# Lower tiles of A transposed by the DMA crossbar as 16-bit planes instead of by TensorE, in a graph kernel on one core

## The chip, the cores and the metric

The kernel runs on one core of one Trainium2 chip. The metric is the device time of one execution in microseconds (us). The profiler's record of one execution is called the trace, and its summary the page. Engines: PE is TensorE (PEld its weight loads), DVE is VectorE, ACT is ScalarE, POOL is GpSimd, SP is SyncE, which here only issues DMA transfers.

## The reference, cut to what matters

```python
h = jnp.maximum(_layernorm(x), 0.0)                # x: 8 x 1024 x 512
z_l, z_g, v = h @ W_lang.T, h @ W_grav.T, h @ W_V.T
zn = z_l / norm(z_l)
A_l = jnp.maximum(zn @ zn.T, 0.0) * not_eye        # 1024 x 1024 for each batch
A_g = jnp.exp(-d2(z_g) / (2 * sigma**2)) * not_eye # d2: squared distances
K_l, K_g = (A * adj / rowsum(A * adj) for A in (A_l, A_g))
K = w_l * K_l + (1 - w_l) * K_g
out = x + (K @ v) @ W_O.T
```

Both A are symmetric before they are multiplied by `adj`, the same 1024 x 1024 matrix for all 8 batches.

## The kernel before, in words

Eight batches run one after the other, seven by one schedule (`last` is False) and the last by another, which the change leaves as it is. Rows and columns are cut into T = 8 tiles of 128. L is the language matrix and G the gravity matrix. Every float32 matrix that goes into a product is split in a high and a low float16 half, and a product is three float16 passes.

A batch of the first seven has two stages on TensorE. The first computes the diagonal of the Gram matrices (`diag`), the values (`v`), rows of norms (`row`), and the 20 pieces of the upper triangle above the diagonal (`off`, in order of rows), which go into the SBUF tile `tri`, in float32. The second stage has steps s = 0 to 8. Step s computes two pieces of the next batch's z (`z_next`, 12 matmuls of 512 columns each) and, from step 1, `aggregate(s - 1)`: the product of K row s - 1 with v, 24 matmuls of 512 columns (L1077).

K row i is made so. Its upper part stands in row i of `tri`. Its lower part is column i of `tri` transposed: TensorE does it (`raws`, L920), one float32 transpose for each 128 x 128 tile, i tiles for L and i for G, into one of three PSUM banks. VectorE's `mask` multiplies lower part (L777, from PSUM) and upper part (L782, from SBUF) with the row of `adj` and sums them; after the mask of G four small instructions (L788 to L791) give the weights `wr`. ScalarE scales L (`scale_language`, L644), VectorE adds G (`combine`, L796), ScalarE rounds to float16 (`high_row`, L640), VectorE makes the rest (`low_row`, L801), and SP issues two crossbar transposes (`transposes`, L413), one for each half, into `KT`, from which TensorE takes them. At the end VectorE adds the product to x (L906) and SP stores it.

Rows 0 and 1 are masked in the first stage (after `off` pieces named in `MASK_AT`), row s + 2 in step s. Each engine runs its instructions in the order written; what lies between engines are semaphores. In step s, VectorE takes: `low_row(s)`, low of z piece 2s, mask L of row s + 2, low of z piece 2s + 1, mask G, `combine(s + 2)`, then the addition for row s - 1. ScalarE takes: `high_row(s)`, high of the two z pieces (L525), `scale_language(s + 2)`. The z pieces and the `off` pieces share a ring of four PSUM banks, so a z piece waits for the low of the piece four before. All row products of the first seven batches use one bank (`kv_bank`).

`adjm` holds two rows of `adj`. SP loads row i + 2 (L391) when `wr` of row i is ready, since row i + 2 takes the place of row i; GpSimd then clears its diagonal tile (`clear_diagonal`, L500), and the mask waits for that. SP's order in step s is: store of row s - 2, the two transposes of K row s, the load of x for row s, the load of `adj` row s + 4.

Of the kernel before, what the change touches and what calls it, by code (L numbers as in the profile page):

```python
# [30 lines left out]
I32 = mybir.dt.int32  # L31
ALU = mybir.AluOpType
# [3 lines left out]
P = 128  # L36
# [7 lines left out]
L, G = 0, 1  # L44
# [4 lines left out]
def gnn_kernel(nc, x, adj, w_lang, w_grav, w_v, w_o, gate_logit, log_sigma, out):  # L49
# [6 lines left out]
    ROW_AT = [sum(T - r for r in range(i)) for i in range(T + 1)]  # L56
# [71 lines left out]
    MASK_AT = {5: (0, L), 7: (0, G), 9: (1, L), 11: (1, G)}  # L128
    SCALE_AT = {8: 0, 12: 1}
# [10 lines left out]
    with ExitStack() as ctx:  # L140
# [9 lines left out]
        colT_bank = kv_bank  # L150

# [9 lines left out]
        tri = sb("tri", [P, 2, ROW_AT[T] * P])  # L161
# [77 lines left out]
        corner_done, exp_ready = sem("corner_done"), sem("exp_ready")  # L239
        raw_full, raw_masked = sem("raw_full"), sem("raw_masked")  # L240
# [19 lines left out]
        def adj_turn(b, i):  # L260

            return (b * T + i) % AB, (b * T + i) // AB + 1

# [49 lines left out]
        def product_bank(i, last):  # L313

            return raw_bank[2] if last and i % 2 == 1 else kv_bank

        def tri_at(m, i, j, n):

            at = (ROW_AT[i] + j - i) * P
            return tri[:, m, at:at + n * P]  # L320
# [29 lines left out]
        def _(sp):  # L350
# [47 lines left out]
            def batch(b, last):  # L398
# [24 lines left out]

                for i in range(AB, 2 * AB):
                    load_adj(b, i)
                lag = KN if last else 2
                for s in range(T + lag):

                    if s >= lag:
                        store(b, s - lag)  # L430
# [3 lines left out]
                    if s < T:  # L434
                        transposes(s)
                    if s >= lag:
# [12 lines left out]
        def _(pool):  # L449
# [55 lines left out]

            def batch(b, last):
# [6 lines left out]
                for i in range(AB, T if last else T + AB):  # L513
                    clear_diagonal(b, i)
# [7 lines left out]
        def _(act):  # L522
# [55 lines left out]
            def batch(b, last):  # L578
# [10 lines left out]
                for kind, k in order(last)[DG:]:  # L589
# [19 lines left out]
                    if kind == "off" and ends_row(k):  # L609
                        exp_row(b, off_pieces[k][1])  # L610
                    if kind == "off" and k in SCALE_AT:
# [6 lines left out]
                for s in range(T + 1):  # L618

                    if s < T and not last:  # L620
                        if s > 0:
                            high_row(b, last, s)
# [3 lines left out]
                    for k in z_behind(s):  # L626
                        if not last:
                            high("z", b + 1, k, where["z", k][0])
                    if s + ahead < T:
                        scale_language(b, s + ahead)  # L630

            def high_row(b, last, i):
# [7 lines left out]
                nc.scalar.activation(kn_of[i % 2][:, HI, :], masked(L, i), ACT.Copy).then_inc(k_hi, 1)  # L640

# [20 lines left out]
        def _(dve):  # L662
# [100 lines left out]
            def mask(b, i, m, last):  # L763
# [8 lines left out]
                scalar, op = ((0.0, ALU.max), (1.0, ALU.min))[m]  # L772
                for piece, (pm, pi, j, n) in enumerate(raw_pieces):
                    if (pm, pi) == (m, i):

                        dve.wait_ge(raw_full, nth(RAW, b, piece))
# [347 lines left out]
```

## Time and profile before

| | |
|---|---|
| time, median of 3 runs | 1312.18 us (1312.12 to 1313.78) |
| profiled execution, its own time | 1311.93 us |
| its span, first to last instruction | 1310.2 us |
| TensorE busy | 98% of the span |
| VectorE, ScalarE, GpSimd busy | 61%, 33%, 12% |
| TensorE clock granted | 1.0 throughout |
| busy share of the DMA queue that SP feeds | 41.6% |

The span leaves out 1.7 us at both ends, which the execution's own time has. A busy share is a mean over the whole span; a batch of the first seven lasts 158.5 us and its stages differ. Rows of a timeline give the start from the span's beginning and the duration; consecutive instructions overlap by some 0.1 us, so what one costs in a row of them is the distance between two starts. Times inside a batch are told here for batch 1, whose second stage lies from 304.5 to 393.2 us.

### The profile page before, as it was taken

How to read it: one execution, taken by the hardware profiler on the slowest of the kernel's cores; microseconds unless marked ns; L12 is line 12 of the kernel's file. 1: busy time of each engine (PE TensorE's matmuls, PEld its weight loads, DVE VectorE, ACT ScalarE, POOL GpSimd, SP SyncE). 2: the span in 40 equal slices, each digit the busy share in tenths (PEclk: the TensorE clock that was granted, in tenths of full speed). 3: DMA queues.
4: the chain of work that ended last, by engine and by line, in shares of the span. 5: the costliest groups of instructions: out<-in, count | busy, mean ns of one | idle time of the engine just before them, and what ended most of it. 6: DMA issues, size and time to landing. Idle time of an engine off the chain costs nothing.

```text
span 1310.2 us, 20390 instructions
## 1 busy us (share of the span) xinstructions
PE 1290.2 (98%) x7995; PEld 709.1 (54%) x7995; DVE 802.4 (61%) x2134; ACT 431.5 (33%) x703; POOL 160.6 (12%) x409
## 2 busy tenths in 40 slices
PE   7999999999999999999999999999999999999998
PEld 4465554655546555555556465564554655546554
DVE  5456774467735676366862677536775367743685
ACT  4334331343214332152331533215332253322231
POOL 4112010210002101030000300112010120100000
PEclk9999999999999999999999999999999999999999
DMA  6015265334644345442554415534264243651147
GB/s 241 1 34 110 67 155 127 90 81 94 154 106 114 65 109 133 113 113 49 136 136 115 97 49 135 139 97 97 57 158 124 82 99 79 145 129 33 49 105 185
DMA packets 233599, 137.65 MB, mean 105 GB/s; under 512 B 198688, under 2 KB 198688, under 8 KB 233504
## 3 DMA queue, kind: packets, MB, share of 16 engines
q1 hardware_dynamic: 233504, 136.36, 41.6%
q8 instruction: 63, 1.03, 0.3%
q14 instruction: 32, 0.26, 0.1%
HBM read 71.30 MB, written 16.78 MB: 67 GB/s over the span
## 4 chain that ended last, share of the span: by engine, by line
PE 85%; DVE 6%; ACT 3%; POOL 2%; issue 2%; DMA 1%; POOLq 0%; SPq 0%; DVEq 0%
PE bank L933 57%; PE bank L1077 23%; PE bank L920 4%; DVE v L676 1%; ACT KT L530 1%; DVE stats L690 1%; POOL ln L476 1%; PE bank L979 1%; DVE kn L682 1%; ACT v L525 1%; DVE mask_g L811 1%; POOL ln L479 0%; ACT tri L585 0%; DMA tri<-in_L_gnn_W_O_dram 0%; POOL ln L478 0%
## 5 line engine op out<-in xcount | busy, mean ns | idle before, releaser
L933 PE MATMUL bank<-zT 128*128 128x128 f16 (+3 forms) x3456 | 381.2, 272 | 0.0
L933 PE MATMUL bank<-hT,W 128*128 128x512 f16 x1536 | 349.1, 379 | 0.0
L933 PEld LDWEIGHTS bank<-zT 128*128 128x128 f16 x3456 | 258.5, 98 | 119.9
L1077 PE MATMUL bank<-v,KT 128*128 128x512 f16 x1152 | 256.1, 379 | 0.0
L933 PEld LDWEIGHTS bank<-hT,W 128*128 128x128 f16 x1536 | 150.0, 98 | 168.5 <-issue 0.6
L1077 PEld LDWEIGHTS bank<-v,KT 128*128 128x128 f16 x1152 | 112.7, 98 | 128.9 <-issue 0.2
L933 PE MATMUL bank<-W,hT 128*128 128x512 f16 x768 | 170.4, 379 | 3.8 <-ACT rows L604 3.8
L525 ACT ACTIVATE zT<-bank 128x512 f16<-128x512 f32 x128 | 75.2, 593 | 293.3 <-PE bank L933 293.3
L676 DVE TENSOR_TENSOR zT<-bank,zT 128x512 f16<-128x512 f32 x128 | 88.2, 689 | 123.3 <-ACT zT L525 123.2
L839 DVE SCALAR_TENSOR_TENSOR tri<-bank,col,rows 128x512 f32<-128x512 f32 (+3 forms) x160 | 93.6, 589 | 78.2 <-PE bank L933 77.0
L500 POOL TENSOR_SCALAR_AFFINE_SELECT adjm<-adjm 128x128 f32<-128x128 f32 x64 | 49.8, 779 | 721.7 <-DMA adjm<-in_adj_dram 721.7
L644 ACT ACTIVATE mask_l<-mask_l,wr 128x1024 f32<-128x1024 f32 x64 | 73.5, 1148 | 169.3 <-DVE wr L791 169.3
L933 PEld LDWEIGHTS bank<-W,hT 128*128 128x128 f16 x768 | 73.5, 98 | 88.7 <-ACT rows L604 5.0
L796 DVE SCALAR_TENSOR_TENSOR mask_l<-mask_g,wr,mask_l 128x1024 f32<-128x1024 f32 x64 | 82.2, 1284 | 52.1 <-ACT mask_l L644 51.4
L653 ACT ACTIVATE tri<-tri,beta 128x1024 f32<-128x1024 f32 (+3 forms) x64 | 49.6, 775 | 189.3 <-DVE tri L839 189.2
L906 DVE SCALAR_TENSOR_TENSOR xr<-bank,vun,xr 128x512 f32<-128x512 f32 x64 | 47.9, 748 | 92.9 <-PE bank L1077 85.2
L1077 PE MATMUL bank<-v,rows 128*128 128x512 f16 x384 | 85.5, 379 | 1.1 <-DVE xr L906 1.1
L920 PE MATMUL bank<-ident,tri 128*128 128x128 f32 x496 | 72.9, 277 | 8.5 <-DMA tri<-in_L_gnn_W_O_dram 6.4
L920 PEld LDWEIGHTS bank<-ident,tri 128*128 128x128 f32 x496 | 61.8, 143 | 28.4 <-issue 6.7
L676 DVE TENSOR_TENSOR v<-bank,v 128x512 f16<-128x512 f32 x64 | 44.1, 690 | 49.0 <-ACT v L525 48.8
L530 ACT ACTIVATE KT<-KT,ln 128x512 f32<-128x512 f32 x56 | 45.5, 812 | 52.1 <-POOL ln L481 51.5
L1077 PEld LDWEIGHTS bank<-v,rows 128*128 128x128 f16 x384 | 37.5, 98 | 44.9 <-DVE xr L906 1.6
(102 smaller groups left out, 916.2 us busy)
## 6 DMA issues: line engine op xcount, KB each, us to landing
adjm<-in_adj_dram SPq DMA_DIRECT2D x64, 512.0 KB, 3.2
xr<-in_x_dram SPq DMA_DIRECT2D x64, 256.0 KB, 2.9
out_dram<-xr SPq DMA_DIRECT2D x64, 256.0 KB, 2.3
KT<-in_x_dram SPq DMA_DIRECT2D x56, 256.0 KB, 3.2
v<-in_x_dram SPq DMA_DIRECT2D x4, 512.0 KB, 12.0
tri<-in_L_gnn_W_O_dram SPq DMA_DIRECT2D x1, 1024.0 KB, 5.5
tri<-in_L_gnn_W_V_dram SPq DMA_DIRECT2D x1, 1024.0 KB, 8.2
tri<-in_L_gnn_W_lang_dram SPq DMA_DIRECT2D x1, 1024.0 KB, 11.2
```

Of the source, the lines that this page charges most:

```text
L500: nc.gpsimd.affine_select(out=d, in_=d, compare_op=ALU.not_equal, fill=0.0, base=0, pattern=[[-1, P]], channel_multiplier=1).then_inc(adj_ ...
L525: nc.scalar.activation(split_target(kind, k, HI), split_source(kind, where), ACT.Copy).then_inc(hi_ready[kind], 1)
L530: nc.scalar.activation(t, t, ACT.Relu, bias=ln[:, i, 3:4], scale=ln[:, i, 1:2]).then_inc(h_ready, 1)
L644: nc.scalar.activation(masked(L, i), masked(L, i), ACT.Copy, scale=wr[:, i % 2, L:L + 1]).then_inc(lscaled, 1)
L653: nc.scalar.activation(t, t, ACT.Exp, scale=beta[:, 0:1]).then_inc(exp_ready, 1)
L676: nc.vector.tensor_tensor(split_target(kind, k, LO), split_source(kind, where), split_target(kind, k, HI), ALU.subtract).then_inc(lo_ready ...
L796: nc.vector.scalar_tensor_tensor(masked(L, i), masked(G, i), wr[:, i % 2, G:G + 1], masked(L, i), ALU.mult, ALU.add).then_inc(k_ready, 1)
L839: return nc.vector.scalar_tensor_tensor(tri_at(m, i, j, n), src, col[:, m, i:i + 1], rows[:, m, j * P:(j + n) * P], op, op)
L906: nc.vector.scalar_tensor_tensor(xr[:, i % 2, :], product_bank(i, last)[:, :], vun[:, 0:1], xr[:, i % 2, :], ALU.mult, ALU.add).then_inc(o ...
L920: return nc.tensor.transpose(dst, src, ident[:, :])
L933: last = nc.tensor.matmul(dst, lhs(pl), rhs(pr), start=at == 0, stop=at == n - 1)
L1077: last = nc.tensor.matmul(product_bank(i, last_batch)[:, :], KT_of[i % KN][:, pl, j, :], v[:, pr, j, :], start=at == 0, stop=at == T * len ...
```

## The change

For the first seven batches the lower tiles no longer come from TensorE. A float32 element is taken as two 16-bit words. GpSimd copies column i of `tri`, word by word, into two dense planes (`split_planes`: 2 x 128 x i words in each partition for each of L and G; one instruction for up to four tiles, and one for each tile beyond), SP issues one crossbar transpose for L and one for G (`transpose_planes`), and ScalarE interleaves the words into the place of the lower part (`merge_planes`), in the tile that `mask` then multiplies in place in one instruction. There is one plane buffer for each matrix and direction.

Rows 1 and 2 are merged at `off` pieces named in `MERGE_AT`, row s + 3 at the end of ScalarE's step s. GpSimd splits row i after it cleared the diagonal of `adj` row i. SP transposes the planes of row s + 3 in step s after the transposes of K row s and the store, and ahead of the load of x and of `adj` row s + 4. K row s + 1, no longer K row s, is split in high and low in step s, behind the z pieces on both engines. Row products take four PSUM banks in turn. `tri` has another order of tiles, in which a column lies at a regular distance.

```diff
...
 I32 = mybir.dt.int32
+U16 = mybir.dt.uint16
...
     ZT = 2 * KC * HALF
-    ROW_AT = [sum(T - r for r in range(i)) for i in range(T + 1)]
+    TILES = T * (T + 1) // 2
+    def tile_at(i, j):
+        return T * i + j if i < T // 2 else T * T - (T + 1) * i + j
...
     MASK_AT = {5: (0, L), 7: (0, G), 9: (1, L), 11: (1, G)}
+    MERGE_AT = {6: (L, 1), 8: (G, 1), 14: (L, 2), 16: (G, 2)}
...
         colT_bank = kv_bank
+        product_banks = {False: [kv_bank] + raw_bank[::-1], True: [kv_bank, raw_bank[2]]}
...
         v = sb("v", [P, 2, T, D], F16)
-        tri = sb("tri", [P, 2, ROW_AT[T] * P])
+        tri = sb("tri", [P, 2, TILES * P])
+        plane = sb("plane", [P, 2, 2 * (T - 1) * P], U16)
+        planeT = sb("planeT", [P, 2, 2 * (T - 1) * P], U16)
...
         corner_done, exp_ready = sem("corner_done"), sem("exp_ready")
+        planes_ready, plane_landed = [sem(f"planes_ready{m}") for m in (L, G)], [sem(f"plane_landed{m}") for m in (L, G)]
+        plane_begun, merged = sem("plane_begun"), [sem(f"merged{m}") for m in (L, G)]
...
             return (b * T + i) % AB, (b * T + i) // AB + 1
+        def planes_of(buffer, m, i):
+            return buffer[:, m, 0:2 * i * P].rearrange("p (w j n) -> p w j n", w=2, j=i)
+        def halves(ap):
+            return ap.rearrange("p j (n w) -> p w j n", w=2)
+        def column(m, i):
+            t = tri[:, m, :].bitcast(U16).rearrange("p (t f) -> p t f", t=TILES)
+            n = min(i, T // 2)
+            groups = [(0, n, halves(t[:, i:i + T * (n - 1) + 1:T, :]))]
+            for j in range(T // 2, i):
+                groups.append((j, 1, halves(t[:, tile_at(j, i):tile_at(j, i) + 1, :])))
+            return groups
...
-            return raw_bank[2] if last and i % 2 == 1 else kv_bank
+            return product_banks[last][i % len(product_banks[last])]
...
-            at = (ROW_AT[i] + j - i) * P
+            at = tile_at(i, j) * P
...
+                def transpose_planes(m, i):
+                    if i > 1:
+                        sp.wait_ge(merged[m], nth(T - 1, b, i - 2))
+                    sp.wait_ge(planes_ready[m], nth(T - 1, b, i - 1))
+                    sp.sem_inc(plane_begun, 1)
+                    sp.dma_start_transpose(planeT[:, m, 0:2 * i * P].rearrange("p (c n) -> p c n", n=P),
+                                           plane[:, m, 0:2 * i * P]).then_inc(plane_landed[m], 16)
                 for i in range(AB, 2 * AB):
+                    if not last:
+                        for m in (L, G):
+                            transpose_planes(m, i - 1)
...
-                    if s >= lag:
+                    if s >= lag and last:
...
                         transposes(s)
+                    if s >= lag and not last:
+                        store(b, s - lag)
+                    if not last and s + 3 < T:
+                        for m in (L, G):
+                            transpose_planes(m, s + 3)
...
+            def split_planes(b, m, i):
+                if i > 1:
+                    pool.wait_ge(plane_landed[m], 16 * nth(T - 1, b, i - 2))
+                if m == L:
+                    pool.wait_ge(off_done, nth(OFF, b, off_piece(L, i - 1, i)))
+                else:
+                    pool.wait_ge(exp_ready, nth(T, b, i - 1))
+                for j, n, words in column(m, i):
+                    ins = nc.gpsimd.tensor_copy(planes_of(plane, m, i)[:, :, j:j + n, :], words)
+                ins.then_inc(planes_ready[m], 1)
...
                 for i in range(AB, T if last else T + AB):
+                    if not last and i <= T:
+                        for m in (L, G):
+                            split_planes(b, m, i - 1)
...
                         exp_row(b, off_pieces[k][1])
+                    if kind == "off" and k in MERGE_AT and not last:
+                        merge_planes(b, *MERGE_AT[k])
...
                     if s < T and not last:
-                        if s > 0:
-                            high_row(b, last, s)
...
                             high("z", b + 1, k, where["z", k][0])
+                    if s + 1 < T and not last:
+                        high_row(b, last, s + 1)
...
                         scale_language(b, s + ahead)
+                    if s + 3 < T and not last:
+                        for m in (L, G):
+                            merge_planes(b, m, s + 3)
...
                 nc.scalar.activation(kn_of[i % 2][:, HI, :], masked(L, i), ACT.Copy).then_inc(k_hi, 1)
+            def merge_planes(b, m, i):
+                act.wait_ge(plane_landed[m], 16 * nth(T - 1, b, i - 1))
+                if m == L and i > 2:
+                    act.wait_ge(k_split, nth(T, b, i - 3))
+                if m == G and i > 1:
+                    act.wait_ge(k_ready, nth(T, b, i - 2))
+                nc.scalar.activation(halves(masked(m, i)[:, 0:i * P].bitcast(U16).rearrange("p (j f) -> p j f", j=i)),
+                                     planes_of(planeT, m, i), ACT.Copy).then_inc(merged[m], 1)
...
                 scalar, op = ((0.0, ALU.max), (1.0, ALU.min))[m]
+                if i > 0 and not last:
+                    dve.wait_ge(merged[m], nth(T - 1, b, i - 1))
+                    nc.vector.scalar_tensor_tensor(masked(m, i)[:, 0:i * P], masked(m, i)[:, 0:i * P], scalar,
+                                                   row[:, 0:i * P], op, ALU.mult, accum_out=part[:, i, m, 0:1])
                 for piece, (pm, pi, j, n) in enumerate(raw_pieces):
-                    if (pm, pi) == (m, i):
-                        dve.wait_ge(raw_full, nth(RAW, b, piece))
+                    if (pm, pi) == (m, i) and last:
+                        dve.wait_ge(raw_full, piece + 1)
...
                         if not last:
-                            if s > 0:
-                                low_row(b, s)
...
                             low("z", b + 1, k, where["z", k][0])
+                    if s + 1 < T and not last:
+                        low_row(b, s + 1)
...
                             if before is not None:
-                                pe.wait_ge(raw_masked, nth(RAW, b, before))
+                                pe.wait_ge(raw_masked, before + 1)
...
                         gram(m, i, j, n, bank_[:, 0:n * P]).then_inc(full["off"], 1)
-                        if k == RAW1_AT:
+                        if k == RAW1_AT and last_batch:
...
-                    turns = 2 if last_batch else 1
+                    turns = len(product_banks[last_batch])
...
                         z_next(2 * s)
-                        if s + ahead < T:
+                        if s + ahead < T and last_batch:
...
                         z_next(k)
-                    if s + ahead < T:
+                    if s + ahead < T and last_batch:
```

## Rows read from the trace of the kernel before

**Rows 1.** Head of the page: engine, busy us (share of the span), instructions.
```profile
span 1310.2 us, 20390 instructions
PE 1290.2 (98%) x7995; PEld 709.1 (54%) x7995; DVE 802.4 (61%) x2134; ACT 431.5 (33%) x703; POOL 160.6 (12%) x409
```
**Rows 2.** Chain that ended last, batch 1's second stage: start us, us, what.
```profile
307.04 0.22 PE bank L920 x2
...
315.90 5.18 PE bank L1077 x24
321.08 2.59 PE bank L933 x12
323.67 0.44 PE bank L920 x4
...
361.38 0.77 PE bank L920 x7
362.14 5.18 PE bank L1077 x24
367.32 5.18 PE bank L933 x24
372.50 5.18 PE bank L1077 x24
...
388.04 5.18 PE bank L1077 x24
```
**Rows 3.** Timeline of VectorE in batch 1: start us, us, instruction, idle before.
```profile
308.08 1.28 DVE L796 SCALAR_TENSOR_TENSOR mask_l<-mask_g,wr,mask_l 128x1024 f32<-128x1024 f32 x1
...
358.69 0.69 DVE L676 TENSOR_TENSOR zT<-bank,zT 128x512 f16<-128x512 f32 x1 [1.33 <-ACT zT L525]
359.30 0.68 DVE L777 SCALAR_TENSOR_TENSOR mask_l<-bank,adjm 128x512 f32<-128x512 f32 x1
...
360.38 0.29 DVE L782 SCALAR_TENSOR_TENSOR mask_l<-tri,adjm 128x128 f32<-128x128 f32 x1
...
364.06 0.16 DVE L788 TENSOR_REDUCE deg<-part 128x2 f32<-128x6 f32 x1
...
364.66 0.16 DVE L791 TENSOR_TENSOR wr<-deg,wk 128x2 f32<-128x2 f32 x1
366.04 1.28 DVE L796 SCALAR_TENSOR_TENSOR mask_l<-mask_g,wr,mask_l 128x1024 f32<-128x1024 f32 x1 [1.22 <-ACT mask_l L644]
367.36 0.75 DVE L906 SCALAR_TENSOR_TENSOR xr<-bank,vun,xr 128x512 f32<-128x512 f32 x1
368.03 1.21 DVE L801 TENSOR_TENSOR kn<-mask_l,kn 128x1024 f16<-128x1024 f32 x1
```
**Rows 4.** Groups by line and shape, VectorE, ScalarE, GpSimd: xcount | busy us, mean ns | idle before.
```profile
L644 ACT ACTIVATE mask_l<-mask_l,wr 128x1024 f32<-128x1024 f32 x64 | 73.5, 1148 | 169.3 <-DVE wr L791 169.3
L539 ACT ACTIVATE kn<-KT 128x512 f16<-128x512 f32 x56 | 35.0, 625 | 1.2 <-DMA hT<-kn 0.7
L640 ACT ACTIVATE kn<-mask_l 128x1024 f16<-128x1024 f32 x32 | 33.4, 1043 | 5.1 <-DVE mask_l L796 3.1 <-DMA KT<-kn 2.0
L782 DVE SCALAR_TENSOR_TENSOR mask_g<-tri,adjm 128x896 f32<-128x896 f32 x8 | 8.7, 1086 | 0.0
L492 POOL TENSOR_SCALAR_AFFINE_SELECT spread<-spread 128x2048 bf16<-128x2048 bf16 x3 | 6.0, 2006 | 0.8 <-POOL spread L492 0.5
```
**Rows 5.** Timeline of SyncE's queue in batch 1: start us, us of issuing.
```profile
364.85 0.33 SPq L391 DMA_DIRECT2D adjm<-in_adj_dram  x1
368.14 0.34 SPq L367 DMA_DIRECT2D out_dram<-xr  x1
368.60 2.65 SPq L413 DMA_TRANSPOSE KT<-kn  x2
```
**Rows 6.** DMA issues of the page: count, KB, median us from issue to landing.
```profile
adjm<-in_adj_dram SPq DMA_DIRECT2D x64, 512.0 KB, 3.2
KT<-kn SPq DMA_TRANSPOSE x48, 3.2
```
**Rows 7.** Timeline of all engines around two of GpSimd's selections.
```profile
356.14 1.21 DVE L801 TENSOR_TENSOR rows<-mask_l,rows 128x1024 f16<-128x1024 f32 x1
356.21 1.30 POOL L500 TENSOR_SCALAR_AFFINE_SELECT adjm<-adjm 128x128 f32<-128x128 f32 x1 [10.28 <-DMA adjm<-in_adj_dram]
...
635.02 0.55 DVE L777 SCALAR_TENSOR_TENSOR mask_l<-bank,adjm 128x384 f32<-128x384 f32 x1
635.24 0.29 POOL L500 TENSOR_SCALAR_AFFINE_SELECT adjm<-adjm 128x128 f32<-128x128 f32 x1 [20.75 <-DMA adjm<-in_adj_dram]
```
**Rows 8.** Windows: us, then busy of PE, PEld, DVE, ACT, POOL, PEclk, DMA share, GB/s.
```profile
305.20:310.50 5.30, 5.30 (x28) 2.68 (x27) 5.21 (x12) 2.01 (x5) 0.00 (x0) 1.00 0.79 102
...
338.58:350.25 11.67, 11.67 (x62) 6.08 (x60) 7.71 (x21) 3.38 (x5) 1.12 (x1) 1.00 0.59 151
```

## The prediction, made before the changed kernel ran

> **What bounds the kernel now.** I read the head of the page first: TensorE is busy 98% of the span, no other engine over 61% [rows 1]. Then the chain of work that ended last, to see whether "busy" also means "decides": through a whole second stage the chain is TensorE's alone, z pieces of 2.59 us, transposes, row products of 5.18 us, back to back [rows 2]. So a microsecond taken from TensorE there is a microsecond gained, until another engine comes too late. How late the others may come is the real question, and for it I read the timelines of VectorE, ScalarE, SP and GpSimd in one batch [rows 3, 5, 7] and the groups by shape [rows 4].
>
> **What is removed.** The chain shows the transposes as gaps between z pieces: 0.22 us for 2 tiles, 0.44 for 4, 0.77 for 7 [rows 2], 0.109 us for a tile. A batch has 2 x (1 + ... + 7) = 56 tiles: 6.1 us; seven batches 42.7 us. The profiled execution's own time is 1311.93 us, so the floor is 1269.2 us (the profiled run lies 0.25 us under the median of 1312.18, so the same figures hold for both). Nothing else leaves TensorE, and nothing is added to it. No stall of TensorE ends by the change, since the stage has none, so a gain beyond this floor is excluded.
>
> **TensorE's new clock.** In batch 1 it starts the stage at 304.2 us. Before product 5 lie 14 z pieces and 5 products, 62.2 us: it starts at 366.4. Product 6 starts at 374.15 (one z piece and one product more), the stage ends at 387.1 and not at 393.2. The last products are the ones in danger: before, K row 7 had all of TensorE's slow steps to be made in; now every step is 10.36 us (2 x 2.59 + 5.18), where it was up to 11.9.
>
> **The loop of ScalarE and VectorE.** ScalarE merges at the end of its step, ahead of the next step's high halves, so VectorE's next low half, and with it its whole next step, waits for the merges. Call W(i) the time when wr of row i is ready. From W(i-1) to W(i): scaling 1.05 (1.148 less the overlap) [rows 4]; two merges; high half 0.6; then on VectorE low 0.6, mask L, low 0.6, low_row 1.15, mask G, and the weights 0.85 [rows 3]. A mask in two instructions is priced 1.25: for row 7 the 896 columns take 1.09 and the 128 some 0.29, less overlap, plus reading the sum [rows 3, 4]. For a merge the trace has no 16-bit copy; the nearest are ScalarE's float16 copies, 0.625 us for 512 and 1.043 for 1024 elements [rows 4], so 0.2 + 0.82 ns an element; for 256 i words, less 0.1 of overlap, 0.1 + 0.21 i us. Bounds: the same copies as they stand below; twice that, 3.1 us for row 7, above, should writing at a stride of four bytes halve the rate, which I don't expect because these copies write 2-byte elements already. The loop is then 7.55 + 0.42 i: 8.8, 9.2, 9.65, 10.1, 10.5 us for rows 3 to 7. W(2): combine of row 1 starts at 308.08 [rows 3] as before, 1.2 for it, then 5.7 of VectorE's step: 315.0. Adding the five loops gives W(7) = 363.25. Beside TensorE's 10.36 each that is no growing delay.
>
> **From W(7) to product 6.** K row 6 is made by then, but its transposes stand on SP behind the load of adj row 9, which waits for W(7). 0.33 to issue the load, 2.65 for the two transposes [rows 5], then 1.9 to land (3.2 from issue to landing [rows 6], less 1.3): 4.9 us, 368.1. Product 6 wants it at 374.15. **The margin is 6 us**, and all that follows is weighed against it.
>
> **GpSimd, SP and DMA.** From W(5) = 342.65 the planes of row 7 go: adj load 3.2 [rows 6], clearing 0.3 [rows 7], the two splits, the issue of transpose G, landing. A split: nearest is the affine selection, 2048 2-byte elements in 2.006 us [rows 4] against 0.29 for 128 [rows 7]: 0.9 ns an element and 0.18 an instruction. Row 7 is 1792 words in 4 instructions, 2.35 us, both matrices 4.7; rows 4 to 7 together 13.7. Bounds: 0.9 ns below, since a copy reads and writes as the selection does; 1.8 above, should the two-byte read at a stride cost two. Issue: 1.33 us for 1024 columns [rows 5], so 2.3 for 1792; landing 1.9 behind it. In all 342.65 + 3.2 + 0.3 + 4.7 + 2.3 + 1.9 = 355.05. ScalarE wants it after W(6) + scaling + merge L, 355.4. It fits by 0.35 us. SP also carries in that step the transposes of row 4 (2.65), two loads and a store, in all some 8.6 of 10.36 us; all of it fits.
>
> GpSimd's speed has a page that speaks against me. By the Trainium skill ("GPSIMD Engine Reference", section 3.1) a tight loop there reaches at best about 1.8 cycles an element at 1.2 GHz, 1.5 ns; the selection's row says 0.9. By the page row 7's planes would come some 2.2 us later and W(7) with them, by itself still inside the margin.
>
> **The shared port.** GpSimd's selection takes 0.29 us beside a VectorE instruction that reads PSUM and one SBUF operand, but 1.30 when it meets low_row, which reads two SBUF operands, and it ends just after low_row does [rows 7]. So GpSimd waits for VectorE there. No row shows VectorE waiting for a long GpSimd instruction; below nothing, above all of the splits, 13.7 us over rows 4 to 7. Walking GpSimd's pieces through VectorE's step, taking turns at each instruction, I find about 0.65 of a split's time in VectorE's way, 8.9 us; if VectorE goes ahead whenever its next instruction is ready, about a third, 4.5. The change also makes lower masks read two SBUF operands where they read PSUM. I take 4.5: W(7) = 367.8, row 6 lands at 372.7, 1.5 us in time.
>
> The Trainium skill ("SBUF — State Buffer", section "Who interferes with whom") says that such a pair blocks for a whole instruction, whoever issued first; the trace agrees for one direction, with 1.30 against 0.29 us. Taken at its word it makes the 8.9 case, which is the first rival.
>
> **Edits costed at nothing.** Rows 1 and 2 are split, transposed and merged while ScalarE and GpSimd wait in the first stage; their masks come 10 us after the planes. Splitting K one step ahead moves low_row ahead of mask G: it delays W by its 1.15 us (counted), and brings K rows to SP early; without it the transposes of row 6 would come after another ScalarE step. Four banks: product 3 starts at 345.7, but the addition for row 2 ends at W(5) + 1.2 + 1.2 + 0.65 = 345.7 and later with every delay, so one bank would stall TensorE 0.5 to 5 us a step; with four the addition is three steps in time. The z ring has 12 us or more.
>
> **The sum.** 1311.93 - 42.7 = 1269.2, and 0.25 us a batch for small waits where a margin of 1.5 us runs out: 1271 us. If the port costs nothing it is 1269.
>
> **Rivals.**
> *Port taken in turns* (chance 0.25): 8.9 us against a margin of 6, TensorE waits 2.9 us a batch at products 5 and 6, 7 x 2.9 = 20 back: 1290 (1275 to 1305). For it: how long the selection waited [rows 7]. Against: VectorE idles before several of its instructions (1.22 and 1.33 us [rows 3]), where a split hurts nobody.
> *DMA queue full* (0.08): two transposes kept the engines busy 0.79 of 5.3 us, 2.1 us each, and at least the 1.33 of their issue. A step had 0.59 of 11.67 = 6.9 us of DMA work [rows 8]; row 7's planes add 3.5 transposes, 4.7 to 7.4 us: 11.6 to 14.3 in a step of 10.36. The excess stands in two steps only, 2 to 8 us, against the same margin: up to 2 us of waiting a batch, 1283.
> *Slower* (0.15): GpSimd's copy costs 1.8 ns an element. The splits of rows 4 to 7 are then 25 us, 0.65 of them in VectorE's way 16 us, and W(7) lies 10 us beyond the margin: 7 x (10 - 6.1) = +27, 1339 us. It decides from delays of 12.1 us, that is from 1.25 ns an element with turns taken.
> *The gaps were no cost of TensorE* is excluded by [rows 2]: they grow by 0.109 a tile.
>
> **How the numbers follow.** No or hardly any wait 0.49, 1269 to 1273; the two partial rivals 0.33, to 1305; the rest 0.18, of which 0.03 falls within 0.2% (1309.3 to 1314.6, about what a measurement can tell from no change) and 0.15 above. Faster 0.82, same 0.03, slower 0.15. Range 1267 to 1310: nothing can fall below the floor but the spread of runs, and 1310 leaves out the 0.18. The likeliest case alone: 1268 to 1273.
>
> **What would show it.** TensorE's chain in batch 1's stage 82.9 us long with no idle before L1077. Splits of row 7 at some 2.3 us a matrix when undisturbed, merges at 1.7. VectorE's combine, low_row and masks at their old durations, or lengthened by up to a GpSimd instruction (1.1 us). If I am wrong, idle time stands on TensorE before products 5 and 6, ended by a DMA into `KT`, and ScalarE waits before merge G for a DMA.

## The result: slower by 0.4%, and the profile after

The changed kernel takes 1318.22 us (median of 17 runs, 1312.88 to 1321.18) against 1312.18 before (17 runs); ratio of the means 1.0036, 95% interval 1.0026 to 1.0046. The forecast was 1271, range 1267 to 1310. The profiled execution took 1321.18 us, its span is 1319.5.

Page of the changed kernel, the lines that answer to [rows 1], and the clock line of its slices:

```profile
span 1319.5 us, 20019 instructions
PE 1267.1 (96%) x7603; PEld 666.8 (51%) x7603; DVE 838.6 (64%) x2050; ACT 545.8 (41%) x801; POOL 300.4 (23%) x591
...
PEclk9999999999989999899999999999999999989999
```

392 matmuls (7 x 56) are gone from TensorE, as planned, but its busy time fell by 23 us and not by 43, while the span grew: it now waits, and part of its work runs at a lower clock. TensorE's timeline in batch 1, where [rows 2] had no gap (odd K rows are split in `rows` and not in `kn`, and K rows 2 and 5, transposed, stand in `rows` and not in `KT`):

```profile
360.89 5.34 PE L1156 MATMUL bank<-v,KT 128*128 128x512 f16 x24
366.06 5.34 PE L1012 MATMUL bank<-hT,W 128*128 128x512 f16 x24
376.26 7.79 PE L1156 MATMUL bank<-v,rows 128*128 128x512 f16 x24 [4.85 <-DMA rows<-rows]
383.88 2.75 PE L1012 MATMUL bank<-hT,W 128*128 128x512 f16 x12
386.47 5.34 PE L1156 MATMUL bank<-v,KT 128*128 128x512 f16 x24
```

Product 4 starts at 360.89 with nothing lost; product 5 waits 4.85 us for the transposes of its K row, and then its 24 matmuls take 7.79 us, not 5.34. The windows around it (busy of PE, PEld, DVE, ACT, POOL, then clock, DMA share, GB/s):

```profile
366.10:371.40 5.30, 5.30 (x25) 2.22 (x23) 1.95 (x2) 3.64 (x3) 0.00 (x0) 1.00 1.05 215
371.40:376.20 4.80, 0.01 (x1) 0.00 (x0) 3.29 (x7) 2.90 (x4) 0.56 (x1) 0.81 1.20 238
376.20:383.90 7.70, 7.64 (x25) 3.00 (x26) 6.35 (x14) 3.18 (x4) 0.51 (x1) 0.67 0.69 150
383.90:386.40 2.50, 2.50 (x13) 1.16 (x12) 0.93 (x2) 0.00 (x0) 0.39 (x1) 1.00 0.57 170
```

The granted clock is full (2.4 GHz) up to the wait, falls to the lower level (1.2 GHz) while TensorE stands idle, stays there for most of product 5 and is full again behind it. The Trainium skill ("TensorE: Matmul & The Clock Gate", section "Part 1: The HAM clock gate") gives an idle array an effective clock of 1.2 GHz and a busy one 2.4; the trace agrees in kind, with 0.81 granted in the wait, 0.67 behind it and 1.00 in the windows beside. The prediction had no term for it.

Batches 1 to 6 look alike: product 5 waits 3.6 to 4.9 us and then takes 6.87 to 8.04 us; in three of them product 4 waits too, 0.2 to 1.2 us. Batch 0 waits 2.8, 1.8 and 1.5 us before products 4, 5 and 6, and its product 4 takes 7.03 us. The waits before L1156 add up to 33.2 us, 0.8 of it in the last batch:

```profile
PE bank L1156 <- DMA rows<-rows: 26.5, 7, 4.9
...
PE bank L1156 <- DMA KT<-kn: 6.7, 6, 2.8
```

The seven slow products are together 14.9 us longer than 5.34 each. So 42.7 us less of transposes, 33.2 of waits, 14.9 of half clock in products: +5.4. The rest of the +9.3 us between the two profiled executions, 3.9, isn't traced but for 2.5 us in matmuls of the head, outside the change (L1058, 16.8 us against 14.3 in L979 before).

Why the row is late stands in SP's queue and GpSimd's timeline:

```profile
348.34 4.79 SPq L458 DMA_TRANSPOSE planeT<-plane  x2
353.18 0.77 SPq L384 DMA_DIRECT2D xr<-in_x_dram  x1
354.00 0.43 SPq L419 DMA_DIRECT2D adjm<-in_adj_dram  x1
354.55 4.13 SPq L441 DMA_TRANSPOSE KT<-kn  x2
358.73 0.57 SPq L395 DMA_DIRECT2D out_dram<-xr  x1
363.88 3.70 SPq L458 DMA_TRANSPOSE planeT<-plane  x2
367.93 0.77 SPq L384 DMA_DIRECT2D xr<-in_x_dram  x1
368.76 0.42 SPq L419 DMA_DIRECT2D adjm<-in_adj_dram  x1
369.31 4.79 SPq L441 DMA_TRANSPOSE rows<-rows  x2
```

```profile
358.98 0.69 POOL L545 TENSOR_SCALAR_AFFINE_SELECT adjm<-adjm 128x128 f32<-128x128 f32 x1 [7.46 <-DMA adjm<-in_adj_dram]
359.63 6.18 POOL L560 COPY plane<-tri 128x1024 uint16<-128x1024 uint16 x8
```

The planes of L have landed when ScalarE starts their merge, at 367.99 us, after a wait of 1.62. The low half of K row 5 is ready at 361.9 us (VectorE's L880, 360.48 to 361.92). Its transposes are issued at 369.31. Before them SP waits for GpSimd's copies of row 7, which end at 365.8, issues the planes, the load of x and the load of `adj`. GpSimd starts those copies only after it has cleared `adj` row 7, whose load went out at 354.00 behind the planes of row 6. And SP and the DMA engines are slower than before: two transposes of a K row take up to 4.79 us to issue in this batch where [rows 5] had 2.65, and a load of `adj` lands 4.3 us after its issue (median of the issues from 300 to 395 us) where [rows 6] had 3.2.

GpSimd's copies are also longer than their work. A copy of 1024 words takes 1.04 us when nothing holds it up and one of 256 words 0.40; but beside a VectorE instruction that reads two SBUF operands a copy of 256 words takes up to 1.39:

```profile
360.48 1.44 DVE L880 TENSOR_TENSOR rows<-mask_l,rows 128x1024 f16<-128x1024 f32 x1
360.79 1.39 POOL L560 COPY plane<-tri 128x256 uint16<-128x256 uint16 x1
```

The four copies of L of row 7 take 4.2 us in this way (359.63 to 363.79), the four of G, which nothing holds up, 2.1. In rows 5 and 6 it is the same: the splits of rows 4 to 7 take 19.1 us in batch 1, and would take about 12 at the undisturbed lengths.

VectorE's masks are longer where GpSimd copies, here in step 1 (lower and upper part of L, against 0.55 and 0.81 for the same shapes of G):

```profile
323.81 1.41 DVE L850 SCALAR_TENSOR_TENSOR mask_l<-mask_l,adjm 128x384 f32<-128x384 f32 x1
325.14 1.64 DVE L861 SCALAR_TENSOR_TENSOR mask_l<-tri,adjm 128x640 f32<-128x640 f32 x1
...
328.45 0.55 DVE L850 SCALAR_TENSOR_TENSOR mask_g<-mask_g,adjm 128x384 f32<-128x384 f32 x1
328.93 0.81 DVE L861 SCALAR_TENSOR_TENSOR mask_g<-tri,adjm 128x640 f32<-128x640 f32 x1
```

Merges by shape in the page of groups:

```profile
L714 ACT ACTIVATE mask_l<-planeT 128x1792 uint16<-128x1792 uint16 x7 | 15.5, 2214 | 12.4 <-DMA planeT<-plane 12.4
...
L714 ACT ACTIVATE mask_g<-planeT 128x256 uint16<-128x256 uint16 x7 | 3.3, 473 | 0.0
```

2.2 us for row 7, 1.13 ns an element. From W(2) to W(7) (L870 ends at 319.68 and at 378.65) the changed kernel takes 59.0 us in batch 1, before 51.0; the prediction had 48.25 without the port and 52.8 with it.

### The profile page after: what moved, and what is told of

Same layout as the page of the kernel before. It is cut to its first block, busy times and chain, and to the rows that moved or that the text cites. A ratio compares the mean times of both kernels' runs of the same rounds, so it can differ in the third digit from the quotient of the medians.

```text
span 1319.5 us, 20019 instructions
## 1 busy us (share of the span) xinstructions
PE 1267.1 (96%) x7603; PEld 666.8 (51%) x7603; DVE 838.6 (64%) x2050; ACT 545.8 (41%) x801; POOL 300.4 (23%) x591
## 4 chain that ended last, share of the span: by engine, by line
PE 36%; issue 32%; POOL 15%; DVE 7%; ACT 4%; DMA 3%; SPq 2%; POOLq 0%; DVEq 0%
PE bank L1012 24%; POOL plane L560 12%; PE bank L1156 10%; DMA rows<-rows 2%; DVE v L751 1%; ACT KT L590 1%; DVE stats L765 1%; PE bank L1058 1%; POOL ln L521 1%; SPq L458 1%; SPq L441 1%; DVE kn L757 1%; ACT v L585 1%; ACT tri L728 1%; POOL adjm L545 1%
## 5 line engine op out<-in xcount | busy, mean ns | idle before, releaser
L1012 PE MATMUL bank<-hT,W 128*128 128x512 f16 x1536 | 341.1, 379 | 0.0
L1156 PE MATMUL bank<-v,KT 128*128 128x512 f16 x1152 | 258.0, 381 | 6.7 <-DMA KT<-kn 6.7
L1156 PEld LDWEIGHTS bank<-v,KT 128*128 128x128 f16 x1152 | 112.4, 98 | 145.1 <-issue 11.3
L560 POOL COPY plane<-tri 128x256 uint16<-128x256 uint16 (+3 forms) x182 | 161.7, 926 | 41.7 <-ACT tri L728 38.9
L545 POOL TENSOR_SCALAR_AFFINE_SELECT adjm<-adjm 128x128 f32<-128x128 f32 x64 | 29.7, 464 | 610.4 <-DMA adjm<-in_adj_dram 603.3
L1156 PE MATMUL bank<-v,rows 128*128 128x512 f16 x384 | 98.7, 420 | 26.6 <-DMA rows<-rows 26.5
L585 ACT ACTIVATE zT<-bank 128x512 f16<-128x512 f32 x128 | 70.4, 582 | 109.6 <-PE bank L1012 109.6
L1156 PEld LDWEIGHTS bank<-v,rows 128*128 128x128 f16 x384 | 40.1, 106 | 83.6 <-issue 47.4
L714 ACT ACTIVATE mask_l<-planeT 128x256 uint16<-128x256 uint16 (+6 forms) x49 | 65.8, 1343 | 14.8 <-DMA planeT<-plane 14.8
```

What stands on the lines that cost most here:

```text
L560: ins = nc.gpsimd.tensor_copy(planes_of(plane, m, i)[:, :, j:j + n, :], words)
L585: nc.scalar.activation(split_target(kind, k, HI), split_source(kind, where), ACT.Copy).then_inc(hi_ready[kind], 1)
L714: nc.scalar.activation(halves(masked(m, i)[:, 0:i * P].bitcast(U16).rearrange("p (j f) -> p j f", j=i)), planes_of(planeT, m, i), ACT.Copy ...
L1012: last = nc.tensor.matmul(dst, lhs(pl), rhs(pr), start=at == 0, stop=at == n - 1)
L1156: last = nc.tensor.matmul(product_bank(i, last_batch)[:, :], KT_of[i % KN][:, pl, j, :], v[:, pr, j, :], start=at == 0, stop=at == T * len ...
```

## The experiments

The kernel before took 1313.8 to 1314.1 us beside them (medians); the ratios are to that. L and G, rows and steps are named as above.

**e1: no split, no plane transposes, no merge.** The calls of `split_planes`, `transpose_planes` and `merge_planes` are left out, and the lower mask reads other tiles, so the kernel leaves out the lower part of A:

```diff
-                    dve.wait_ge(merged[m], nth(T - 1, b, i - 1))
-                    nc.vector.scalar_tensor_tensor(masked(m, i)[:, 0:i * P], masked(m, i)[:, 0:i * P], scalar,
+                    if m == G:
+                        dve.wait_ge(exp_ready, nth(T, b, 0))
+                    nc.vector.scalar_tensor_tensor(masked(m, i)[:, 0:i * P], tri_at(m, 0, 0, i), scalar,
```

> For the first seven batches the splits, the plane transposes and the merges are left out; the lower mask reads tiles of row 0 of tri instead (same shape, both operands in SBUF), so the output is another. If TensorE's own work is what the prediction said (56 tiles of 0.109 us in each of seven batches) and nothing else in the change costs TensorE time, no product waits and the time is 1269 to 1271 us. A rival says that moving the K row split or the four banks cost something by themselves: then it stays above 1275 us.

Measured 1271.15 us, ratio 0.968 (0.9664 to 0.9696); the profiled execution took 1269.96. No product waits. The first term of the sum, 42.7 us, is right, and the order of the K rows and the four banks cost TensorE nothing.

**e2: planes filled with a constant.**

```diff
-                    ins = nc.gpsimd.tensor_copy(planes_of(plane, m, i)[:, :, j:j + n, :], words)
+                    ins = nc.gpsimd.memset(planes_of(plane, m, i)[:, :, j:j + n, :], 0)
```

> GpSimd fills the planes with a constant in the same pieces instead of copying words, so it writes as many elements but reads nothing; the lower tiles are lost. The port theory: VectorE lost some 5.3 us a batch to GpSimd's reads (its masks and low halves of K lasted longer), a third of the 10.7 us by which W(7) came late; without it the waits of 3.6 to 4.9 us before product 5 all but vanish and with them the half clock behind them: 1270 to 1280 us. The rival, that the merges of ScalarE and the DMA queue make the delay and VectorE would have been idle anyway: 1300 us or more.

1271.06 us, ratio 0.9675 (0.9661 to 0.969): the whole gain is back, with all merges and all crossbar transposes in place. So ScalarE and the DMA queue alone don't make the delay. (The port's 5.3 of 10.7 us, in the expectation, is half and not a third.) But the run changed two things at once. VectorE's masks are short again, and GpSimd's fills are shorter than the copies, 3.36 us for row 7 where the copies took 6.18; of these 2.8 us some 2.1 are the waits of the copies for VectorE, and 0.7 are the fill's own:

```profile
342.51 0.29 POOL L545 TENSOR_SCALAR_AFFINE_SELECT adjm<-adjm 128x128 f32<-128x128 f32 x1 [7.45 <-DMA adjm<-in_adj_dram]
342.75 3.36 POOL L560 MEMSET plane<- 128x1024 uint16 x8
```

Run e10 separates VectorE's loss from GpSimd's duration.

**e3: SP's order in steps 4 to 6.**

```diff
-                    if s < T:
+                    if s < T and (last or s < 5):
                         transposes(s)
                     if s >= lag and not last:
                         store(b, s - lag)
+                    if not last and 4 <= s < T - 1:
+                        transposes(s + 1)
```

> Only SP's order in steps 4 to 6 is changed: the transposes of K row 5 go ahead of the planes of row 7, and those of K row 6 ahead of the load of adj row 9. K row 5 was split at 361.9 us and its transposes were issued at 369.3, behind planes that waited for GpSimd. If this queue is what makes product 5 wait, it waits no more; the wait moves to product 6, 1 to 4 us, and the time falls to 1290 to 1305 us. If lateness of the loop of VectorE and ScalarE decides whatever SP does, the time stays within 3 us of 1318.

1284.8 us, ratio 0.9781 (0.9766 to 0.9795), faster than before. Product 5 waits in no batch; product 6 waits 0.2 to 1.9 us in batches 1 to 6 and runs at full speed behind it, here in batch 1:

```profile
365.21 5.34 PE L1158 MATMUL bank<-v,rows 128*128 128x512 f16 x24
370.40 2.75 PE L1014 MATMUL bank<-hT,W 128*128 128x512 f16 x12
374.70 5.34 PE L1158 MATMUL bank<-v,KT 128*128 128x512 f16 x24 [1.55 <-DMA KT<-kn]
```

The expected lower end was 1290; it gained more, since the short waits that remain set off no half clock, but for one of 2.9 us before product 4 of batch 0 (7.03 us). Some 33 of the 49 us between the change and its floor hang on where the transposes of the last K rows (5 and 6, and with them 7, which the edit moves too) stand in one queue.

**e4: TensorE kept busy in the wait.**

```diff
+                    for _ in range(0 if last_batch else {5: 20}.get(i, 0)):
+                        nc.tensor.matmul(product_bank(i, last_batch)[:, :], W[2][:, HI, 0, 0:P], W[2][:, HI, 1, :], start=True, stop=True)
                     pe.wait_ge(kt_ready[i % KN], kt_landed(b, i))
```

> TensorE gets 20 extra matmuls of 512 columns (4.3 us) in front of product 5 in the first seven batches, into the bank that the product then overwrites; nothing else changes and the output is the same. The wait there is 3.6 to 4.9 us, so they fill it. If the half clock behind the wait (7.79 us instead of 5.34 for product 5) is set off by the idle time, the time falls by 2 to 2.4 us a batch, 14 to 17 us: 1302 to 1306 us. If the slow product comes from something else, such as the DMA queue or the weights' reads, nothing changes or it gets up to 5 us longer: 1318 to 1325 us.

1315.06 us, ratio 1.0018 (1.0004 to 1.0032), 3 us under the change and not 14 to 17. What the clock does is as expected, 1.00 granted from 370.5 to 380.8 us:

```profile
370.83 4.48 PE L1153 MATMUL bank<-W 128*128 128x512 f16 x20
375.58 5.36 PE L1158 MATMUL bank<-v,rows 128*128 128x512 f16 x24 [0.27 <-DMA rows<-rows]
380.77 2.75 PE L1012 MATMUL bank<-hT,W 128*128 128x512 f16 x12
384.71 5.34 PE L1158 MATMUL bank<-v,KT 128*128 128x512 f16 x24 [1.19 <-DMA KT<-kn]
```

With TensorE busy, the clock stays full and product 5 takes 5.36 us in place of 7.79, so idle time sets off the slow product. But the 2.4 us saved are partly spent: product 6 now waits 1.19 us for its own row, which the slow product had hidden, and 0.6 to 2.7 us in the other batches from 1 on, once with a slow product behind it (7.03 us). (The rest is that batch 0 waits at product 4, which got no extra work, and that 4.3 us of it are more than some batches' waits.) Half clock is a real cost, but removing it alone is no cure.

**e5: e3 with one product bank.**

```diff
-        product_banks = {False: [kv_bank] + raw_bank[::-1], True: [kv_bank, raw_bank[2]]}
+        product_banks = {False: [kv_bank], True: [kv_bank, raw_bank[2]]}
```

> Kernel e3 (SP's order changed, 1284.8 us), and in the first seven batches all row products in one bank as before the change. The theory says that the addition of a row ends up to 5 us after the next product could start, because it stands behind combine on VectorE, so one bank makes TensorE wait in most steps, 1 to 5 us each, with half clock behind the longer waits: above 1320 us. If the four banks were of no use it stays at 1285.

1352.4 us, ratio 1.0296 (1.0281 to 1.0312), 68 us over e3. In batch 1 product 1 waits 3.7 us for VectorE's addition (L987) and runs slow behind it, products 4 and 5 wait 2.5 and 2.8:

```profile
335.64 7.04 PE L1158 MATMUL bank<-v,KT 128*128 128x512 f16 x24 [3.74 <-DVE xr L987]
```

Over the run 26 products wait for it, 59.4 us in all, 0.2 to 3.8 each. The prediction's "0.5 to 5 us a step" was the right size, though not in every step. The four banks are what the other parts need.

**e6: shorter merges.** In the changed kernel:

```diff
-                nc.scalar.activation(halves(masked(m, i)[:, 0:i * P].bitcast(U16).rearrange("p (j f) -> p j f", j=i)),
-                                     planes_of(planeT, m, i), ACT.Copy).then_inc(merged[m], 1)
+                nc.scalar.activation(masked(m, i)[:, 0:i * P], planeT[:, m, 0:2 * i * P].bitcast(I32), ACT.Copy).then_inc(merged[m], 1)
```

> The changed kernel, with merges that convert 128 i 32-bit integers instead of interleaving 256 i words: half the elements, the same bytes written, other numbers. GpSimd's copies, the port, SP and the DMA work stay. The merges stand in the loop of ScalarE and VectorE; for rows 3 to 7 they get some 0.5 to 1.1 us shorter, twice each, 8 us in all, where the measured delay of W(7) is 10.7 us of which the port is 5.3. If the loop is what decides, W(7) comes 6 to 8 us sooner and the wait before product 5 shrinks to 0 to 1 us: 1272 to 1285 us. If only the port decides, as the run with constant planes could also be read, it stays above 1300.

1301.31 us, ratio 0.9909 (0.9888 to 0.993). The first branch failed: ScalarE was busy 65 us less, but W(2) to W(7) in batch 1 fell from 59.0 only to 57.0 us, and product 5 still waits 3.5. The 17 us that it gained are shorter waits (21.5 us of TensorE in place of 33.2) and less half clock. ScalarE now waits for planes, 48.1 us in place of 14.8:

```profile
ACT mask_l L714 <- DMA planeT<-plane: 25.0, 16, 3.2
...
ACT mask_g L714 <- DMA planeT<-plane: 23.1, 21, 2.1
```

So with shorter merges the chain over the planes is the bound for the last rows, and the loop of ScalarE and VectorE isn't.

**e7: e3, with GpSimd splitting row i before it clears `adj` row i.**

```diff
-                    if not last and i <= T:
+                    if not last and i == AB:
                         for m in (L, G):
-                            split_planes(b, m, i - 1)
+                            split_planes(b, m, 1)
+                    if not last and i < T:
+                        for m in (L, G):
+                            split_planes(b, m, i)
                     clear_diagonal(b, i)
```

In SP's steps 4 to 6 `transposes(s + 1)` stands behind the planes and ahead of x and `adj`.

> Kernel e3, and GpSimd splits row i before it clears the diagonal of adj row i, not after: the copies need no adj. SP then issues the transposes of K rows 5 and 6 after the planes and ahead of x and adj. The chain from W(5) over adj row 7 to the planes of row 7 is cut, so ScalarE no longer waits for planes; port and merges stay. The gaps of 1 to 2 us before product 6 fall to 0 to 0.5: 1275 to 1282 us. The rival is that GpSimd's copies move under other VectorE instructions and cost as much there: 1283 to 1290.

1269.55 us, ratio 0.9671 (0.9655 to 0.9687). No product of the first seven batches waits; this is the floor. The copies of row 7 run from 340.32 us, 5.6 us before the same row's `adj` is even cleared, and the transposes of K rows 5 and 6 are issued 10 and 8 us before their products start:

```profile
340.32 5.24 POOL L562 COPY plane<-tri 128x1024 uint16<-128x1024 uint16 x8 [4.90 <-DMA planeT<-plane]
345.96 0.29 POOL L547 TENSOR_SCALAR_AFFINE_SELECT adjm<-adjm 128x128 f32<-128x128 f32 x1 [0.41 <-DMA adjm<-in_adj_dram]
```

```profile
350.82 2.81 SPq L441 DMA_TRANSPOSE rows<-rows  x2
...
360.13 3.49 SPq L441 DMA_TRANSPOSE KT<-kn  x2
```

**e8: e7, and ScalarE copies G's words for rows 3 to 7**, in the same pieces.

```diff
                         high_row(b, last, s + 1)
+                    if s + 3 < T and not last:
+                        split_g(b, s + 3)
...
+            def split_g(b, i):
...
+                for j, n, words in column(G, i):
+                    ins = nc.scalar.activation(planes_of(plane, G, i)[:, :, j:j + n, :], words, ACT.Copy)
+                ins.then_inc(planes_ready[G], 1)
```

> Kernel e7, and for rows 3 to 7 ScalarE copies the words of G into the plane behind high_row, where it waits 4 to 6 us in each step for wr; GpSimd copies L alone. Output the same. The port is held half as long, W(7) comes 2 to 3 us sooner, no product waits: 1270 to 1275 us. The rival: the copy on ScalarE (2.2 us for row 7) and the later planes of G lengthen its own chain: 1278 us or more.

1269.94 us, ratio 0.9668 (0.9654 to 0.9682): the same as e7. Where nothing waits any more, fewer copies on GpSimd buy nothing. In batch 1 W(7) comes 1.6 us sooner (the expectation had 2 to 3), and W(2) to W(7) takes 53.7 us where e7 has 54.3.

**e9: GpSimd's order of e7 with SP's order of the change.** The diff shown for e7, applied to the changed kernel alone.

> The changed kernel with GpSimd's order alone changed (row i split before the diagonal of adj row i is cleared); SP's order stays that of the change. The theory is now that the planes' chain decides: wr of row 5, adj row 7, clearing, two splits, two transposes, two merges, wr of row 7. Taken out, it removes the waits before planes (14.8 us in seven batches) and SP reaches the transposes of K row 5 some 4 us sooner: no wait before products 5 and 6, 1269 to 1273 us. If SP's order was needed too, product 6 waits for a row queued behind the load of adj row 9: 1275 to 1285 us.

1296.44 us, ratio 0.9861 (0.9844 to 0.9878): the rival's way, and 11 us over its upper end. Product 5 waits in no batch; W(2) to W(7) is 54.3 us as in e7. Product 6 waits 1.4 to 3.8 us, and four of seven times it then runs slow:

```profile
376.93 7.03 PE L1159 MATMUL bank<-v,KT 128*128 128x512 f16 x24 [2.31 <-DMA KT<-kn]
```

```profile
370.59 0.33 SPq L419 DMA_DIRECT2D adjm<-in_adj_dram  x1
371.03 3.52 SPq L441 DMA_TRANSPOSE KT<-kn  x2
```

K row 6's transposes stand behind the load of `adj` row 9, which waits for W(7) at 370.6: the very path that the prediction had priced, at 4.9 us from W(7) to the landing, where it took 6.4 here. Both edits are needed: 22 us from GpSimd's order alone, 33 from SP's alone, 49 from both.

**e10: fills as long as the copies.** e2, with each piece filled a second time in a tile of its own.

```diff
+                    nc.gpsimd.memset(planes_of(pad, m, i)[:, :, j:j + n, :], 0)
                     ins = nc.gpsimd.memset(planes_of(plane, m, i)[:, :, j:j + n, :], 0)
```

> As the run with constant planes (1271.06 us), but each piece is filled twice, once in a tile of its own: GpSimd is busy 6.7 us for row 7, longer than its copies took with all their waits (6.2 us), and still reads nothing. If its duration is the cost, by the planes' chain, the waits before product 5 come back and the time is 1300 us or more. If VectorE's longer masks are the cost, it stays at 1270 to 1275 us. Both shares show as something between.

1311.14 us, ratio 0.9989 (0.9976 to 1.0003). GpSimd reads nothing, VectorE's instructions are short again (busy 807 us against 839), and yet product 5 waits 3.6 us in batch 1 and W(2) to W(7) is 58.1 us. So GpSimd's duration alone, without what its reads do to VectorE, is enough for nearly the whole delay. (The fills are not an exact copy of the durations: 6.7 us for row 7 and 3.6 for row 4, where the copies took 6.2 and 2.4, so the shares can't be read to the microsecond.) This doesn't acquit the port: the copies are that long because they wait for VectorE. In the changed kernel 25 of the 84 copies that take a single tile of rows 5 to 7 keep their 0.40 us; in e7, where they meet other VectorE instructions, 62 do, and row 7 takes 5.2 us. Whether undisturbed copies, 4.1 us for row 7, would have left a wait was not run; fills of 3.4 us left none (e2).

## Why the prediction was wrong, by its own steps

**Removed transposes and floor: right.** 42.7 us, 1269.2; e7 measured 1269.55 (profiled 1269.41), e1 1269.96 profiled.

**"It fits by 0.35 us": the step that failed.** The planes' chain from W(5) was priced at 12.4 us to the landing of G. The planes of L had landed at 367.99, 15.3 us after W(5), where the same terms give 10.05. SP was still issuing the planes of row 6 and x and sent `adj` row 7 off 1.3 us after W(5) (352.72 to 354.00), a term that was missing; the load took 5.0 us where 3.2 was taken; clearing 0.65 for 0.3; the copies of L 4.2 for 2.35. The last term was right: 4.1 us from the issue of L's planes to the merge, for 4.2. A fit of 0.35 us over six terms is no fit, and I had not asked why the copies stand behind `adj` at all, which they don't need. W(5) itself was late as well: 43.7 us after the stage's start and not 38.5, the figure without the port, by longer merges and masks. e6, e7 and e10 show this chain to be what the last rows wait for.

**The margin was set against one row only.** I checked product 6 behind W(7). The row that failed was 5: its transposes were queued behind the planes of row 7, so a late GpSimd reached TensorE through SP without passing VectorE or ScalarE. I had listed SP's 8.6 us of work in 10.36 and called it a fit, but a queue in order needs its waits added, not its work. The signs that the prediction named for being wrong came in part: idle time before product 5, in batch 0 before product 6 too, and ScalarE waiting for planes, though before the merge of L and not of G.

**Half clock: absent.** Every wait was priced at its length. Behind the waits of batches 1 to 6 product 5 took 1.5 to 2.7 us more.

**The path over W(7).** It exists too. It was priced at 4.9 us and took 6.4 in e9. In e7, where W(7) waits for no planes, it comes 3.9 us before product 6 starts, where the prediction had 6.35 with the port counted: K row 6 was in time there only because SP issued it before the load of `adj` row 9.

**The port: priced for one side only.** What VectorE lost was nearly right: its instructions were lengthened by 5.3 us in batch 1 over rows 3 to 6 (1.7, 0.9, 1.2, 1.6 in steps 1 to 4), 0.9 of it in one small instruction of the weights (L868, 1.03 us), close to the 4.5 taken. The Trainium skill ("SBUF — State Buffer", section "Who interferes with whom") has such a pair block each other, whoever issued first, and the trace agrees: VectorE too waits for GpSimd's copies (0.55 us becomes 1.41 above). What GpSimd would lose was put at nothing, although [rows 7] showed it (0.29 us became 1.30): its splits of rows 4 to 7 took 19.1 us and not 13.7. In e7 VectorE's loss remains, W(2) to W(7) takes 54.3 us where e2, whose fills read nothing, takes 51.6, and TensorE waits for none of it; e10 has the delay without that loss.

**GpSimd's price: right.** 0.9 ns an element and 0.18 us an instruction were taken, 1.10 and 0.41 us for 1024 and 256 words; undisturbed copies took 1.04 and 0.40, which is 0.83 ns an element and 0.2 us. The 1.5 ns of the Trainium skill ("GPSIMD Engine Reference", section 3.1) are above what this copy took.

**Merges:** 2.2 us for row 7 where 1.57 was taken, 3.7 us over rows 3 to 7 with both matrices. Inside the bounds given. With them and no loss to the port W(2) to W(7) takes 51.6 us (e2), not 48.25.

**The slower rival** was given 0.15 with another mechanism, 1.8 ns an element. GpSimd's rate was half of that, so the side came true by luck: by smaller waits, 33.2 us in all, and a clock that added 14.9. Its own sums are a little off too: 1.8 ns give 24 us of splits and not 25, and 12.1 us of delay are reached at 1.33 ns and not 1.25.

## What to carry to other kernels

When an engine that was always busy is freed, look at each consumer's input in the order of the queue that issues it, and add that queue's waits: a late producer two steps ahead can hold up a row that has long been ready. Move work that has no data to wait for (here the copies) ahead of the wait in its own queue before judging its price. Where two engines share a port, price the loss of both, and add the loss to the chain in which each stands. A wait of TensorE costs more than its length once the granted clock falls, so the few waits of some microseconds come first.

## What the runs showed of the hardware beyond that

- TensorE's granted clock went to the lower level (1.2 GHz) in waits of 3.6 to 4.9 us, and 24 matmuls of 512 columns then took 6.87 to 8.04 us and not 5.34; with extra matmuls in the wait they took 5.36 (e4). A wait of 2.31 us did it too (7.03 us, e9), while one of 3.19 us was followed by full speed (5.35 us, e5): its length alone doesn't tell.
- A crossbar transpose's issue on SP isn't of fixed length: two of 1024 columns took 2.61 to 4.79 us in one batch, the longest in the window with DMA shares above 1.
- A copy of 16-bit words from a four-byte stride took 0.83 ns an element on GpSimd behind some 0.2 us (1.04 us for 1024, 0.40 for 256); a fill took 0.95 and 0.31 us. ScalarE's merges, writing at that stride, took 1.13 ns an element, its dense copies 0.82.
- GpSimd's fills, which read nothing, were not lengthened beside VectorE (all 98 of 256 words took 0.31 us on average in e2, the copies 0.83), and VectorE was busy 796 us there against 839.
